# Another order in an image loop: two state buffers, the next image's first convolution at the end of the step

**Trace summary.** The page is one execution under the profiler, slowest core; times in us unless marked ns, Lnnn a source line. Parts: engine busy times, 40 slices in busy tenths (PEclk is TensorE's granted clock), DMA queues, the critical chain, the costliest instruction groups (busy, mean ns, idle before and its releaser), DMA issues. The chain is left out here.

```text
span 3539.5 us, 45425 instructions
## 1 busy us (share of the span) xinstructions
PE 3148.7 (89%) x13030; PEld 1764.5 (50%) x13031; DVE 2219.8 (63%) x3980; ACT 1985.3 (56%) x3227; POOL 341.9 (10%) x578
## 2 busy tenths in 40 slices
PE   5888888888888888888888886959999899999998
PEld 2333333333333333333333332955555578888886
DVE  4788777788788788888878875563332233344334
ACT  4888777788788888887888874203332211111111
POOL 0000000000000000000000000202222211112111
PEclk9999888999999999999999997559999999999999
DMA  4000000000000000000000001603433312113111
GB/s 131 21 20 17 23 15 23 17 20 23 20 18 23 20 20 20 23 20 17 23 20 17 23 20 45 210 10 127 133 128 107 111 65 104 60 60 109 68 60 48
DMA packets 105814, 180.55 MB, mean 51 GB/s; under 512 B 28954, under 2 KB 42603, under 8 KB 105260
## 3 DMA queue, kind: packets, MB, share of 16 engines
q1 hardware_dynamic: 92332, 135.96, 11.6%
q0 software_dynamic: 13440, 44.05, 3.8%
HBM read 112.17 MB, written 67.80 MB: 51 GB/s over the span
## 5 line engine op out<-in xcount | busy, mean ns | idle before, releaser
L296 PE MATMUL Y<-xs,conv_w 128*128 128x512 f32 x1028 | 537.8, 648 | 128.2 <-ACT xs L448 112.4
L325 PE MATMUL Z<-pair,w 128*64 128x400 f32 x2048 | 439.7, 529 | 91.3 <-ACT pair L455 91.3
L596 DVE TENSOR_TENSOR pair<-hT 128x800 f32<-128x800 f32 (+1 forms) x384 | 481.5, 1281 | 4.3 <-ACT hT L471 0.4
L455 ACT ACTIVATE pair<-pair,vectors 128x800 f32<-128x800 f32 (+1 forms) x384 | 445.9, 1177 | 1.9 <-DVE pair L596 0.4
L296 PEld LDWEIGHTS Y<-xs,conv_w 128*128 128x128 f32 x1028 | 183.8, 199 | 420.8 <-ACT xs L448 212.2
L1419 ACT ACTIVATE region<-ffn_GU 128x512 f32<-128x512 f32 x80 | 47.9, 599 | 534.9 <-PE ffn_GU L1367 485.6
L462 ACT ACTIVATE r<-Z,vectors 128x400 f32<-128x400 f32 x512 | 289.6, 590 | 43.1 <-PE Z L325 33.4
L325 PEld LDWEIGHTS Z<-pair,w 128*64 128x64 f32 x2048 | 113.9, 137 | 391.6 <-ACT pair L455 231.1
L1454 DVE TENSOR_TENSOR ffn_hid_lo<-region,ffn_hid_hi 128x512 fp32r<-128x512 f32 x80 | 55.4, 693 | 373.9 <-ACT ffn_hid_hi L1429 373.9
L301 PE MATMUL Y<-xc,conv_w 128*128 128x512 f32 x514 | 266.9, 601 | 0.0
L1188 PE MATMUL ffn_RGU<-region,ffn_x_T 128*128 x704 | 258.2, 489 | 1.5 <-ACT ffn_x_T L1212 1.5
(11 more groups left out here) (193 smaller groups left out, 5414.8 us busy)
## 6 DMA issues: line engine op xcount, KB each, us to landing
y_d<-ffn_y SPq DMA_DIRECT2D x88, 256.0 KB, 2.4
sim_d<-sim_rows SPq DMA_DIRECT2D x64, 200.0 KB, 1.9
idx_all<-idx_d SPq DMA_DIRECT2D x64, 200.0 KB, 2.5
h_d<-h SPq DMA_DIRECT2D x64, 160.0 KB, 2.0
ffn_h_in<-h_d SPq DMA_DIRECT2D x40, 256.0 KB, 2.8
xn_d<-ffn_xn SPq DMA_DIRECT2D x40, 256.0 KB, 2.1
region<-xn_d SPq DMA_DIRECT2D x10, 1024.0 KB, 9.4
region<-h_d SPq DMA_DIRECT2D x10, 1024.0 KB, 11.5
```

The costliest lines, as they stand in the source:

```text
L296: pe.matmul(Y[:, 0:D], conv_w[:, l, m, :], xs[:, 2 * m:2 * m + D], start=(m == 0), stop=False)
L325: mm = pe.matmul(Z[c % 2][PG * m:PG * m + PG, 0:CW], w2[:, :], pair[:, c, :, HALF * m:HALF * m + HALF], start=True, stop=True)
L455: act.activation(pair[:, lo:hi, :, :], pair[:, lo:hi, :, :], ACT.Relu, bias=b1).then_inc(pair_done, hi - lo)
L596: dve.tensor_tensor(pair[:, lo:hi, :, :].rearrange("p c i j -> p (c i) j"), hT[:, CH * lo:CH * hi].unsqueeze(2).to_broadcast(shape), hT[:, ...
```

**Timings so far.**

- median of 3 runs: 3542.33 us (3530.87 to 3543.61)
- profiled execution: its time, its span: 3542.47 us, 3539.5 us
- TensorE, VectorE, ScalarE busy in the span: 89%, 63%, 56%
- the same from 100 to 2100 us, inside the image loop: 1743.91, 1594.63, 1615.19 of 2000 us
- granted TensorE clock from 100 to 2100 us: 0.97 of full speed
- `L296` matmuls (state blocks of the convolutions): idle just before them: 128.2 us, 112.4 of it ended by ScalarE `xs` `L448`
- `L325` matmuls (pair chunks): idle just before them: 91.3 us, ended by ScalarE `pair` `L455`
- one pair relu of one chunk (`L455`, 800 elements): 0.96 us

**Reference program.**

```python
x = relu(batchnorm(upsample(enc)))                 # 64 x 512
for l in range(4):
    y1, y2 = split(conv1d(x, conv_ws[l]) + b)      # 5 taps
    c = soft_sign(cond_ws[l] @ repeat(enc, 2) + cond_b)
    x = sigmoid(y1) * (y2 + c) + x
h = out_w @ x + out_b                              # 80 x 512
xn = layernorm(layernorm(h)) * gamma + beta
f = xn @ W1.T                                      # 80 x 128
pair = relu(f[:, None] - f[None, :] + b1)          # 80 x 80 x 128
sim = W3 @ relu(W2 @ pair + b2) + b3               # 80 x 80, zero diagonal
# attention of each row over its 8 largest of sim, then h + layernorm(h) + its output
```

**Change tried.** There are two state buffers, used in turn. On TensorE, layer 0 of image b+1 stands ahead of `third(1)`, and the transposes behind both; `wqkv` and the conditioning matmuls stand behind layer 1, and layer 2 ahead of chunks 2 and 3. On ScalarE, the upsampling relus stand ahead of `h`, gate 0 and the state copy of layer 0 of image b+1 are at the end of the step, and the copies, spreads and relus of the rest have another order. On VectorE, `conv_out(0)` of image b+1 is at the end of the step. The functions `gate`, `top_copy` and `conv_out` move out of `step` with the image and slot as arguments.

```diff
-        xs = sb("xs", [128, PAD])
+        xs = sb("xs", [128, 2, PAD])
 # TensorE, step
                     mm.then_inc(hT_psum, 1)
+                conv_layer(1)
+                if tok:
+                    at_least(pe, h_done, b)
+                    start(n, o + 1)
+                if prs:
                     for k in range(KD):
                         mm = pe.matmul(G[0:S, 1, 0:3 * KQ], xnT[:, k, :], wqkv[:, k, :], ...
                     mm.then_inc(qkv_psum, 1)
-                conv_layer(1)
                 chunk(0)
                 chunk(1)
+                conv_layer(2)
                 chunk(2)
                 chunk(3)
-                conv_layer(2)
                 third(0)
...
                 chunk(7)
+                if tok:
+                    layer(0, b + 1, 1 - e)
+                third(1)
                 if att:
                     pe.wait_ge(ao_done, a + 1)
                     pe.transpose(G[:, 1, 0:S], aon[:, :], ident[0:S, 0:S]).then_inc(aoT_psum, 1)
                 if tok:
-                    pe.wait_ge(h_done, b + 1)
-                    start(n, o + 2)
-                third(1)
-                if tok:
-                    layer(0, b + 1, 1 - e, turn)
+                    turn()
 # ScalarE, step
-                gate(0)
                 if prs:
                     act.wait_ge(hT_psum, p + 1)
                     act.activation(hT[:, :], X[:, KD * S:KD * S + S], ACT.Copy).then_inc(hT_done, 1)
-                (hx; absolute(n, o + 1); condition(n, o, [L - 1]))
-                top_copy(0)
                 pair_relu(0, 1)
                 pair_relu(1, 2)
-                gate(1)
-                relu(0)
-                pair_relu(2, 3)
-                relu(1)
-                pair_relu(3, 4)
-                top_copy(1)
-                relu(2)
-                relu(3)
-                pair_relu(4, 6)
-                gate(2)
-                top_copy(2)
-                relu(4)
-                pair_relu(6, 8)
-                (prob)
-                gate(3)
+                gate(1, b)
+                pair_relu(2, 3)
+                absolute(n, o + 1)
+                top_copy(1, b, e)
+                relu(0)
+                relu(1)
+                pair_relu(3, 4)
+                pair_relu(4, 5)
+                gate(2, b)
+                relu(2)
+                relu(3)
+                (hx)
+                top_copy(2, b, e)
+                pair_relu(5, 6)
+                relu(4)
+                condition(n, o, [L - 1])
+                pair_relu(6, 8)
+                (prob)
+                gate(3, b)
                 relu(5)
                 relu(6)
-                top_copy(3)
-                spread(0)
-                (h)
-                relu(7)
-                upsampled(n, o + 1, "top")
-                upsampled(n, o + 1, "bottom")
-                (aoT)
-                (sim_rows)
-                spread(1)
-                spread(2)
-                (xnT)
+                top_copy(3, b, e)
+                upsampled(n, o + 1, "top")
+                upsampled(n, o + 1, "bottom")
+                (h)
+                spread(0)
+                relu(7)
+                gate(0, b + 1)
+                (sim_rows)
+                (aoT)
+                (xnT)
+                top_copy(0, b + 1, 1 - e)
+                spread(1)
+                spread(2)
 # VectorE, step
-                conv_out(0)
...
+                if tok:
+                    dve.wait_ge(x_top, 5 * b + 6)
+                    dve.tensor_copy(xc[0:CC, 1 - e, 0, 0:D - 2], xs[0:CC, 1 - e, 4:2 + D]).then_inc(xc_top, 1)
                 (aon)
...
-                    dve.wait_ge(x_top, 5 * b + 6)
-                    dve.tensor_copy(xc[0:CC, 1 - e, 0, 0:D - 2], xs[0:CC, 4:2 + D]).then_inc(xc_top, 1)
                 (xn, hx_scale, hx_shift)
+                if tok:
+                    conv_out(0, b + 1, 1 - e)
                 (h1)
```

More of the change, by code:

```diff
@@ L287, in upsample, with layer @@
                 mm.then_inc(up_done, 1)
-            def layer(l, b, e, between=None):
+            def layer(l, b, e):
                 pe.wait_ge(x_top, 5 * b + l + 1)
                 pe.wait_ge(x_bot, 5 * b + l + 1)
-                if l == 0:
-                    pe.wait_ge(xc_top, L * b + 1)
                 for m in range(2):
-                    pe.matmul(Y[:, 0:D], conv_w[:, l, m, :], xs[:, 2 * m:2 * m + D], start=(m == 0), stop=False)
-                if between:
-                    between()
+                    pe.matmul(Y[:, 0:D], conv_w[:, l, m, :], xs[:, e, 2 * m:2 * m + D], start=(m == 0), stop=False)
                 pe.wait_ge(xc_top, L * b + l + 1)
@@ L376, in step @@
                     pe.wait_ge(soft_done, b + 2)
-                    pe.matmul(C[0:S, 0:D], tok_w[:, :], xs[0:CC, 2:2 + D], start=True, stop=True).then_inc(tok_done, 1)
+                    pe.matmul(C[0:S, 0:D], tok_w[:, :], xs[0:CC, e, 2:2 + D], start=True, stop=True).then_inc(tok_done, 1)
                 chunk(7)
+                if tok:
+                    layer(0, b + 1, 1 - e)
+                third(1)
                 if att:
@@ L394, in first @@
                 upsample(n, o)
+                pe.wait_ge(xc_top, 1)
                 layer(0, 0, 0)
-                pe.wait_ge(soft_done, 1)
-                start(n, o + 1)
                 pe.wait_ge(att_w_in, 16 * 6)
@@ L424, in upsampled @@
                 act.wait_ge(up_done, b + 1)
+                at_least(act, tok_done, b - 1)
                 y = Y[:, :].rearrange("p (s t) -> p t s", s=2)
-                dst, q, sig = {"top": (xs[0:CC, 2:2 + D], slice(0, CC), x_top),
-                               "bottom": (xs[CC:, 1:1 + D], slice(CC, 2 * CC), x_bot),
+                dst, q, sig = {"top": (xs[0:CC, e, 2:2 + D], slice(0, CC), x_top),
+                               "bottom": (xs[CC:, e, 1:1 + D], slice(CC, 2 * CC), x_bot),
                                "fifth": (xc[0:CC, e, 0, 0:D - 2], slice(0, CC), xc_top)}[part]
@@ L431, in upsampled, with gate, top_copy @@
                                bias=up_shift[q, :], scale=up_scale[q, :]).then_inc(sig, 1)
+            def gate(l, b):
+                act.wait_ge(conv_done, L * b + l + 1)
+                act.activation(th[CC:, :], Y[0:CC, 0:D], ACT.Tanh, bias=gate_b[:, l:l + 1],
+                               scale=0.5).then_inc(th_done, 1)
+            def top_copy(l, b, e):
+                act.wait_ge(x_bot, 5 * b + l + 2)
+                act.activation(xs[0:CC, e, 2:2 + D], xs[CC:, e, 1:1 + D], ACT.Copy).then_inc(x_top, 1)
+                if l + 1 < L:
+                    act.activation(xc[0:CC, e, l + 1, 0:D - 2], xs[CC:, e, 3:1 + D], ACT.Copy).then_inc(xc_top, 1)
             def step(n, o, tok, prs, att):
@@ L437, in step @@
                 p_slot = (e + 1) % 2
[L439 to L450, removed]
                 def pair_relu(lo, hi):
@@ L471, in step @@
                     act.activation(hT[:, :], X[:, KD * S:KD * S + S], ACT.Copy).then_inc(hT_done, 1)
+                pair_relu(0, 1)
+                pair_relu(1, 2)
+                if tok:
[8 more added lines that the diff above has]
+                pair_relu(4, 5)
+                if tok:
+                    gate(2, b)
+                relu(2)
+                relu(3)
                 if prs:
@@ L477, in step @@
                 if tok:
-                    absolute(n, o + 1)
+                    top_copy(2, b, e)
+                pair_relu(5, 6)
+                relu(4)
+                if tok:
                     condition(n, o, [L - 1])
-                top_copy(0)
-                pair_relu(0, 1)
-                pair_relu(1, 2)
-                gate(1)
-                relu(0)
-                pair_relu(2, 3)
-                relu(1)
-                pair_relu(3, 4)
-                top_copy(1)
-                relu(2)
-                relu(3)
-                pair_relu(4, 6)
-                gate(2)
-                top_copy(2)
-                relu(4)
                 pair_relu(6, 8)
@@ L508, in step @@
                     act.activation(h[:, :], C[0:S, 0:D], ACT.Identity, bias=tok_b).then_inc(h_done, 1)
+                spread(0)
                 relu(7)
                 if tok:
-                    upsampled(n, o + 1, "top")
-                    act.wait_ge(x_top, 5 * b + 5)
-                    upsampled(n, o + 1, "bottom")
-                if att:
-                    act.wait_ge(aoT_psum, a + 1)
-                    act.activation(aoT[0:KQ, :], G[0:KQ, 1, 0:S], ACT.Copy).then_inc(aoT_done, 1)
+                    gate(0, b + 1)
                 if prs:
@@ L520, in step @@
                     act.activation(sim_rows[:, :], W[:, 0:CW], ACT.Identity, bias=b3).then_inc(sim_rows_done, 1)
-                spread(1)
-                spread(2)
+                if att:
+                    act.wait_ge(aoT_psum, a + 1)
+                    act.activation(aoT[0:KQ, :], G[0:KQ, 1, 0:S], ACT.Copy).then_inc(aoT_done, 1)
                 if tok:
@@ L533, in first @@
```

(21 more changed lines are left out.)

**Effect.** New time over old: 1.033, so slower.

The changed kernel takes 3665.38 us (median of 4 runs, 3626.45 to 3674.47) where the kernel before takes 3542.97 us in the same runs: a ratio of 1.033, 95% interval 1.026 to 1.040. It is slower. The profiled execution is the quickest of the four, 3626.45 us; the mean granted clock of its TensorE is 0.929 of full, and 0.917, 0.921 and 0.918 in the other three. In the profiled pair the span goes from 3539.5 to 3623.7 us, 84.2 us more.

The account below looks back on a forecast made before the run. The in-order ScalarE and VectorE queues, for which TensorE waits, set the step: 27.2 + 6.4 = 33.6 us, 1.3 more, shaded to 1.15, times 62 is 71, added to 3542. Predicted 3612 us, between 3525 and 3675.

Parts of the forecast that it names:

- VectorE would keep layers 1 and 2 where they were: Image loop: differences wait for hT, so the 3 us earlier convolution is lost; outputs stay near 7.75 and 15.8 us.
- Two operations between layer 2's state copy and gate 3: ScalarE: a pair relu (0.96 us) and layer 3's spread (0.73 us) move gate 3 from 21.41 to about 22.8 us.
- h near 27.2 us: Step's tail: two upsampling relus (1.56 us) stand ahead of h, partly hidden; h starts near 27.2 instead of 25.45 us.
- 6.4 us from h to the next step: Step's tail: from h to the next L345 weight loads, 6.4 us instead of 6.81.
- The sum, 33.6 us a step: Whole image-loop step: 27.2 + 6.4 us, 1.3 more; shaded to 1.15, times 62 is 71 us.
- The strongest way to be wrong: 1 us less idle between gates 1 and 3, tail 1.56 us shorter: step about 31.3 us, kernel 3480 us.

**Why the forecast of "slower" held, and which of its terms did not.**

The main cause of the measured outcome, 1.033 of the time before, is the inner order on ScalarE and TensorE: state copies ahead of the relus, layer 2's convolution ahead of chunks 2 and 3. With that order alone put back, the kernel took 3525.75 us, 0.9919 of before. In the profiled executions the image loop of that kernel is 99 us shorter than that of the changed one (2077.6 against 2176.6 us): 53 us by steps that are 0.84 us shorter at full clock, 46 us by a clock that is low less often.

**VectorE would keep layers 1 and 2 where they were.** Right, with layer 2 even 0.4 us earlier than forecast. The forecast had the earlier first convolution lost, because VectorE writes the state of layers 1 and 2 behind the differences, and these wait for hT. It put the differences near 3.0 us into the step and the two outputs near 7.75 and 15.8; they came at 2.99, 7.64 and 15.43 us (before: 2.53, 7.70 and 15.48). In the step read above, the conditions of layer 1's output were met at 1040.34 us, when its tanh ended, and the output began at 1041.39, behind a difference and the qkv sum. Layer 2 shows it more strongly: its convolution started 9.78 us into the step in place of 11.55, and its tanh ended at 13.75, but its output still began at 15.43, right behind the last differences. The Trainium skill ("TensorE: Matmul & The Clock Gate", "Architectural detail: the array is 16× 32×32, not 1× 128×128") says that ScalarE and VectorE take their work strictly in order, and the trace agrees.

**Two operations between layer 2's state copy and gate 3 would move gate 3 from 21.41 to 22.8 us.** Right in kind, too large: gate 3 came at 22.22. The terms were a pair relu of 0.96 us and a spread (the copy that spreads the conditioning over the positions) of 0.73 us. They add up to 23.1 and not to 22.8, and the forecast gives no reason for the difference. The spread cost nothing: in the kernel with the inner order of before it is there too, and from state copy to gate 3 are 4.50 us, as against 4.48 in the kernel before, where ScalarE waited 0.76 us in that place for the scores. And the pair relu was worth only 0.34 us: with it moved ahead of the copy the full-clock step went from 32.76 to 32.42 us, as the relu of chunk 4 then waited 0.53 us for its matmul. Chunk 4 comes 17.62 us into the step, as against 16.48 with the inner order of before, most likely because chunks 2 and 3 now stand behind the convolution. No run put these two chunks back alone. The forecast mentioned this cost and did not carry it to chunk 4.

**h near 27.2 us, and 6.4 us from h to the next step.** Measured 26.64 and 6.12 us. From gate 3 to h the forecast counted 4.4 us, and 4.42 were measured. The upsampling relus ahead of h do delay it, by 0.4 us beyond gate 3's delay, and the shorter way behind h gives back 0.7 us.

**The sum, 33.6 us a step, shaded to 1.15 us more than before, 71 us in all.** Here it failed. A step at full clock takes 32.76 us, 0.5 more than before, worth 30 us. Of the 0.84 us that the sum is too large, 0.58 stand in gate 3 and 0.28 in the way behind h. The forecast had no term for TensorE's clock at all, and the clock's cost in the loop grew from 58 to 113 us in the profiled pair. An order's cost that was more than twice too large stood in for a part of a clock's cost that was missing. The direction came out of the forecast's own mechanism, with 30 us of the slowdown. That 3665 us still fell inside the range, whose top was 3675, is luck.

**Why the clock is low more often.** The convolution of layer 2 now comes right behind chunk 1 and waits 2.38 us for its state, a single gap where the kernel before had three shorter ones up to there: 1.62 us ahead of layer 1's convolution, 0.95 and 0.44 us ahead of chunks 2 and 3. These are the rows of the kernel before:

```profile
1006.25 1.98 PE L296 MATMUL Y<-xs,conv_w 128*128 128x512 f32 x4 [1.62 <-ACT xs L448]
...
1011.54 0.89 PE L325 MATMUL Z<-pair,w 128*64 128x400 f32 x4 [0.95 <-ACT pair L455]
...
1012.87 0.89 PE L325 MATMUL Z<-pair,w 128*64 128x400 f32 x4 [0.44 <-ACT pair L455]
...
1013.69 1.98 PE L296 MATMUL Y<-xs,conv_w 128*128 128x512 f32 x4
```

41 of the 72 stretches at half clock began just behind it, and the four matmuls there took 3.68 us in place of 1.98. With 1.8 us of constant matmuls put into the gap, at the same 32.77 us for a full-clock step, none of the 41 was left, and the kernel went from 1.033 to 1.0106 of before. With the same matmuls some 7 us later in the step and the gap left open, 31 were. So the gap is needed for these drops, but it does not bring one each time: in the step from 1033.75 us on the same 2.38 us brought none. The Trainium skill ("TensorE: Matmul & The Clock Gate", "HAM oscillation — how this bites in real kernels") describes a loop in which a wait for data lowers the clock again in each round; the trace agrees in kind, in 41 of the 63 steps.

**What stays open.** 30 more stretches began 22 to 25 us behind hT, near the upsampling, and the kernel before has its 18 there. They vanished when the same matmuls were put behind chunk 3, and also when the gap was filled in a step of 32.43 us, but not in one of 32.77 us. What decides on them was not found, and neither was what decides in which steps the 2.38 us gap brings a drop. No run filled a gap of the kernel before or of the kernel with its inner order, so how much of the 3494.65 us is owed to the filler rather than to the change is open.

**The strongest way to be wrong,** 3480 us by less idle time between gates 1 and 3 and a shorter tail, did not happen in this kernel. Its two terms, 1 and 1.56 us, taken from 33.6 give a step of 31.0 us and not the 31.3 that it names. The shorter tail came in part: from gate 3 to the next step it is 10.54 us in place of 10.85. The gain between the gates did not, and with the inner order of before the step is 31.92 us, 0.36 less than before, and the kernel 0.8% faster than before. With the pair relu of chunk 5 moved and the gap filled it ran in 3494.65 us.

**What to carry to other kernels.**

Before an operation is moved ahead in an in-order queue, find what its consumer waits for next: here layer 2's convolution started 1.8 us earlier, VectorE wrote its result no earlier, and what was pushed behind (chunks 2 and 3, one pair relu) was late instead. Where TensorE is the busiest engine, count its gaps by place and length and not by their sum, and compare matmul durations of one shape before and after: here a mean that grew at the same commonest length pointed to a lower clock. Split a loop's time into its steps at full clock and the rest: here the filler took the rest from 113 to 77 us and left the step as it was. A filler of useless matmuls in the longest gap is a cheap test, and was a gain on the changed kernel.

**What the runs showed of the hardware.**

- Extra work made a kernel faster. In the changed kernel with chunk 5's pair relu moved, 1.8 us of matmuls in each step, which compute nothing that is used, took 3586.18 us down to 3494.65 us, with the granted clock from 100 to 2100 us up from 0.95 to 1.00.
- The granted clock was at full or at half of it (2.4 or 1.2 GHz), and matmuls within a drop took longer: four of one convolution 3.68 us in place of 1.98. The loop lost less than half of the time at half clock: 112.7 us for 270 in the changed kernel, 57.9 for 143 in the kernel before.
- A gap of one length did not bring a drop each time. In the changed kernel the same 2.38 us gap came in nearly every step, and 41 of 63 steps had a drop behind it; with the pair relu of chunk 5 moved, 19 had, at the same gap. With 1.8 us of it filled none had.
- A step of one kernel is repeated to within some hundredths of a us at full clock, so a median over steps tells an order's effect of 0.3 us apart (1% of a step) where the runs' own times scatter by 48 us in the changed kernel (3626.45 to 3674.47).
